# Last stage of a four-stage transformer: products, rounding, shift and row addition dealt out anew among VectorE, ScalarE and GpSimd

### What is the reference?

```python
def _act_fake_quant(x, clip_factor):
    scale = jax.nn.sigmoid(clip_factor) * jnp.max(jnp.abs(x)) / QMAX      # QMAX = 127
    return jnp.clip(_ste_round(x / scale), -QMAX - 1.0, QMAX) * scale     # one scale for the whole tensor

def _L1_ffn_ref(x, clip_x, clip_down, w_gate, w_up, w_down):              # w_gate, w_up: 704 x 256
    xq = _act_fake_quant(x, clip_x[0])                                    # weights: one scale per row
    gate = jnp.einsum('bsh,ih->bsi', xq, _weight_fake_quant(w_gate))
    up = jnp.einsum('bsh,ih->bsi', xq, _weight_fake_quant(w_up))
    h = _act_fake_quant(jax.nn.silu(gate) * up, clip_down[0])
    return jnp.einsum('bsi,hi->bsh', h, _weight_fake_quant(w_down))

x = x + _L1_ffn_ref(_layernorm(x), ...)
```

### What does the change do?

Units with an odd number make their product on GpSimd: ScalarE copies up out of PSUM with its scale (`up_sb`, two buffers) and TensorE may overwrite the PSUM buffer after that copy. The maximum of a unit follows one unit later on VectorE, and Silu has four buffers. In the down loop ScalarE rounds out of `h_sb` (four `hq` buffers), VectorE clips, GpSimd takes the constant off, and VectorE adds the rows, in each turn clip, addition of the tile three back, scaling of the tile two back.

```diff
 Q_LAST = FFQ - (Q_TILES - 1) * P
 ROUND = 1.5 * 2.0 ** 23
 QCOLS = 512
+HQ_RING = 4
+SILU_RING = 4
 Q_CHUNKS = [(at, min(QCOLS, TOKENS - at)) for at in range(0, TOKENS, QCOLS)]
 
 
...
         diag = sb("diag", [P, 2, P], F32)
         ones = sb("ones", [P, P], F32)
         down_row = sb("down_row", [P, DIM], F32)
-        silu_sb = sb("silu", [P, 2, QCOLS], F32)
-        hq = sb("hq", [P, 2, Q_TILES, P], F32)
+        silu_sb, up_sb = sb("silu", [P, SILU_RING, QCOLS], F32), sb("up", [P, 2, QCOLS], F32)
+        hq = sb("hq", [P, HQ_RING, Q_TILES, P], F32)
         hq16 = sb("hq16", [P, 2, Q_TILES, P], F16)
         out_sb = sb("out", [P, 2, DIM], F32)
         ident = sb("ident", [P, P], F32)
...
         q_ready, wq_ready = sem("q_ready"), sem("wq_ready")
         w_inv_ready, rounded, clipped, hq_rounded = (sem(s) for s in ("w_inv_ready", "rounded", "clipped", "hq_rounded"))
         t_full, t_done, yt_done, row_full = sem("t_full"), sem("t_done"), sem("yt_done"), sem("row_full")
-        scales_ready = sem("scales_ready")
+        scales_ready, up_done, pool_hid = sem("scales_ready"), sem("up_done"), sem("pool_hid")
         gu_full, silu_done, hid_done = sem("gu_full"), sem("silu_done"), sem("hid_done")
         hq_ready, hq16_ready, o_full, o_mul, o_done = (sem(s) for s in ("hq_ready", "hq16_ready", "o_full", "o_mul", "o_done"))
         stored = [sem(f"stored{i}") for i in range(2)]
...
         UNITS = [(f, c) for c in range(len(Q_CHUNKS)) for f in range(Q_TILES)]
 
         Q_PARTS = ((0, Q_TILES - 1, P), (Q_TILES - 1, Q_TILES, Q_LAST))
+
+        def on_pool(k):
+
+            return k % 2 == 1
+
+        def pool_units(k):
+
+            return sum(on_pool(i) for i in range(k + 1))
+
+        def wait_product(eng, k):
+
+            if on_pool(k):
+                eng.wait_ge(pool_hid, pool_units(k))
+            else:
+                eng.wait_ge(hid_done, k + 1 - pool_units(k))
 
         def tile_rows(f):
             return P if f < Q_TILES - 1 else Q_LAST
...
                 nc.gpsimd.tensor_scalar(gate, gate, ROUND + QMAX, ROUND - QMAX - 1.0, ALU.min, ALU.max).then_inc(clipped, 1)
                 pool.wait_ge(clipped, 1)
                 nc.gpsimd.tensor_scalar(w_q[:, 0, :, :].rearrange("p f d -> p (f d)"), gate, -ROUND, 1.0, ALU.add, ALU.mult).then_inc(wq_ready, 1)
-                for k in range(2):
+                def largest_of_all(k):
                     pool.wait_ge(part_ready, k + 1)
                     nc.gpsimd.partition_all_reduce(amax[:, k:k + 1], part[:, k:k + 1], P, bass.bass_isa.ReduceOp.max).then_inc(amax_ready, 1)
 
-                def add_rows(k):
-                    pool.wait_ge(o_mul, k + 1)
-                    nc.gpsimd.tensor_tensor(out_sb[:, k % 2, :], out_sb[:, k % 2, :], x_sb[:, k, :], ALU.add).then_inc(o_done, 1)
+                largest_of_all(0)
+                for k, (f, c) in enumerate(UNITS):
+                    rows, (at, cols) = tile_rows(f), Q_CHUNKS[c]
+                    if on_pool(k):
+                        pool.wait_ge(silu_done, k + 1)
+                        pool.wait_ge(up_done, pool_units(k))
+                        nc.gpsimd.tensor_tensor(h_sb[0:rows, f, at:at + cols], silu_sb[0:rows, k % SILU_RING, 0:cols], up_sb[0:rows, k // 2 % 2, 0:cols],
+                                                ALU.mult).then_inc(pool_hid, 1)
+                largest_of_all(1)
 
                 for k in range(TILES):
-                    add_rows(k)
+                    pool.wait_ge(hq_ready, k + 1)
+                    if k >= 2:
+                        pool.wait_ge(o_full, k - 1)
+                    for lo, hi, rows in Q_PARTS:
+                        last = nc.gpsimd.tensor_scalar(hq16[0:rows, k % 2, lo:hi, :], hq[0:rows, k % HQ_RING, lo:hi, :], -ROUND, 1.0,
+                                                       ALU.add, ALU.mult)
+                    last.then_inc(hq16_ready, 1)
 
             @block.scalar
             def _(act):
...
                 for k, (f, c) in enumerate(UNITS):
                     rows, cols = tile_rows(f), Q_CHUNKS[c][1]
                     act.wait_ge(gu_full, k + 1)
-                    if k >= 2:
-                        act.wait_ge(hid_done, k - 1)
-                    nc.scalar.activation(silu_sb[0:rows, k % 2, 0:cols], gate_ps[k % 2][0:rows, 0:cols], ACT.Silu,
+                    if k >= SILU_RING:
+                        wait_product(act, k - SILU_RING)
+                    nc.scalar.activation(silu_sb[0:rows, k % SILU_RING, 0:cols], gate_ps[k % 2][0:rows, 0:cols], ACT.Silu,
                                          scale=w_act[0:rows, f:f + 1]).then_inc(silu_done, 1)
+                    if on_pool(k):
+                        if k >= 4:
+                            wait_product(act, k - 4)
+                        nc.scalar.activation(up_sb[0:rows, k // 2 % 2, 0:cols], up_ps[k % 2][0:rows, 0:cols], ACT.Copy,
+                                             scale=w_act[0:rows, Q_TILES + f:Q_TILES + f + 1]).then_inc(up_done, 1)
+                act.wait_ge(scales_ready, 2)
                 for k in range(TILES):
-                    act.wait_ge(hq_ready, k + 1)
-                    if k >= 2:
-                        act.wait_ge(o_full, k - 1)
+                    if k >= HQ_RING:
+                        act.wait_ge(hq16_ready, k - HQ_RING + 1)
                     for lo, hi, rows in Q_PARTS:
-                        last = nc.scalar.activation(hq16[0:rows, k % 2, lo:hi, :], hq[0:rows, k % 2, lo:hi, :], ACT.Copy, bias=-ROUND)
-                    last.then_inc(hq16_ready, 1)
+                        last = nc.scalar.activation(hq[0:rows, k % HQ_RING, lo:hi, :], h_sb[0:rows, lo:hi, P * k:P * (k + 1)], ACT.Copy,
+                                                    scale=inv[0:rows, 1:2], bias=ROUND)
+                    last.then_inc(hq_rounded, 1)
 
             @block.vector
             def _(dve):
...
                 dve.wait_ge(q_ready, GROUPS)
 
 
+                step(nc.vector.memset(hmaxes[:, :], 0.0))
+
+                def largest(k):
+                    f, c = UNITS[k]
+                    rows, (at, cols) = tile_rows(f), Q_CHUNKS[c]
+                    wait_product(dve, k)
+                    return nc.vector.tensor_reduce(hmaxes[0:rows, k:k + 1], h_sb[0:rows, f, at:at + cols], AX.X, ALU.max,
+                                                   apply_absolute_value=True)
+
                 for k, (f, c) in enumerate(UNITS):
                     rows, (at, cols) = tile_rows(f), Q_CHUNKS[c]
-                    dve.wait_ge(silu_done, k + 1)
-                    nc.vector.scalar_tensor_tensor(h_sb[0:rows, f, at:at + cols], up_ps[k % 2][0:rows, 0:cols],
-                                                   w_act[0:rows, Q_TILES + f:Q_TILES + f + 1], silu_sb[0:rows, k % 2, 0:cols],
-                                                   ALU.mult, ALU.mult).then_inc(hid_done, 1)
-                    if k == 0:
-                        step(nc.vector.memset(hmaxes[:, :], 0.0))
-                    dve.wait_ge(hid_done, k + 1)
-                    last = nc.vector.tensor_reduce(hmaxes[0:rows, k:k + 1], h_sb[0:rows, f, at:at + cols], AX.X, ALU.max,
-                                                   apply_absolute_value=True)
-                step(last)
+                    if not on_pool(k):
+                        dve.wait_ge(silu_done, k + 1)
+                        nc.vector.scalar_tensor_tensor(h_sb[0:rows, f, at:at + cols], up_ps[k % 2][0:rows, 0:cols],
+                                                       w_act[0:rows, Q_TILES + f:Q_TILES + f + 1], silu_sb[0:rows, k % SILU_RING, 0:cols],
+                                                       ALU.mult, ALU.mult).then_inc(hid_done, 1)
+                    if k >= 1:
+                        largest(k - 1)
+                step(largest(len(UNITS) - 1))
                 nc.vector.tensor_reduce(part[:, 1:2], hmaxes[:, :], AX.X, ALU.max).then_inc(part_ready, 1)
                 activation_scale(1)
 
...
                         dve.wait_ge(stored[k % 2], 16 * (k // 2))
                     nc.vector.tensor_tensor(out_sb[:, k % 2, :], y_ps[k % 2][:, 0:DIM], down_row[:, :], ALU.mult).then_inc(o_mul, 1)
 
+                def add_rows(k):
+                    dve.wait_ge(o_mul, k + 1)
+                    nc.vector.tensor_tensor(out_sb[:, k % 2, :], out_sb[:, k % 2, :], x_sb[:, k, :], ALU.add).then_inc(o_done, 1)
+
                 for k in range(TILES):
-                    if k >= 2:
-                        dve.wait_ge(hq16_ready, k - 1)
-                    for lo, hi, rows in Q_PARTS:
-                        last = nc.vector.tensor_scalar(hq[0:rows, k % 2, lo:hi, :], h_sb[0:rows, lo:hi, P * k:P * (k + 1)],
-                                                       inv[0:rows, 1:2], ROUND, ALU.mult, ALU.add)
-                    last.then_inc(hq_rounded, 1)
                     dve.wait_ge(hq_rounded, k + 1)
                     for lo, hi, rows in Q_PARTS:
```

(17 more changed lines are left out.)

### Where does the old version spend its time?

How to read it: one execution, slowest core, us unless ns; L and a number is a source line. 1 busy time by engine, 2 the same in 40 slices (tenths; PEclk the granted TensorE clock), 3 DMA queues, 4 the chain that set the end, 5 groups by cost and what they waited for, 6 DMA issues and landing times. The chain is left out here.

```text
span 3530.8 us, 78984 instructions
## 1 busy us (share of the span) xinstructions
PE 2854.7 (81%) x25545; PEld 1853.3 (52%) x25546; DVE 1967.3 (56%) x5006; ACT 1596.0 (45%) x4199; POOL 1087.2 (31%) x1909
## 2 busy tenths in 40 slices
PE   6998998998998810888888768888888888889646
PEld 3655665665666510555555525555555555555412
DVE  4666666666666557222222246666666566666598
ACT  4455454454555432333333335455455455555333
POOL 3333333333333200222222134333334333333212
PEclk9999999999999955889999859999999999999875
DMA  2000000000000063000000160000000000000201
GB/s 72 16 19 13 14 18 13 16 17 13 20 13 15 5 202 117 25 25 24 25 25 25 33 203 13 16 18 13 14 18 13 14 18 13 13 16 12 67 0 38
DMA packets 80231, 111.62 MB, mean 32 GB/s; under 512 B 9067, under 2 KB 66363, under 8 KB 79627
## 3 DMA queue, kind: packets, MB, share of 16 engines
q1 hardware_dynamic: 74666, 95.48, 8.7%
q0 software_dynamic: 5472, 14.95, 1.3%
HBM read 86.54 MB, written 23.86 MB: 31 GB/s over the span
## 5 line engine op out<-in xcount | busy, mean ns | idle before, releaser
L326 POOL TENSOR_SCALAR att_probs<-att_probs,att_rinv 100x361 f32<-100x361 f32 x1024 | 577.0, 576 | 1343.2 <-DVE att_rinv L532 1340.1
L538 DVE COPY att_pt<-att_ptps 128x300 f32<-128x300 f32 x1024 | 433.1, 464 | 335.6 <-PE att_ptps L697 334.5
L432 ACT ACTIVATE att_probs<-att_masked,att_negmax 100x361 f32<-100x361 f32 x512 | 301.5, 590 | 467.4 <-DVE att_negmax L524 467.4
L432 ACT ACTIVATE att_probs<-att_score,att_negmax 100x361 f32<-100x361 f32 x512 | 283.1, 558 | 393.5 <-DVE att_negmax L527 393.5
L524 DVE CUSTOM_DVE_ANT_0 att_masked<-att_score,att_maskb 100x361 f32<-100x361 f32 x512 | 252.7, 532 | 244.7 <-PE att_score L688 241.7
L715 PE MATMUL att_av<-att_pt,att_v 128*64 128x100 f32 (+1 forms) x6144 | 379.0, 258 | 3.0 <-DVE att_pt L538 2.8
L527 DVE TENSOR_REDUCE att_negmax<-att_score 100x2 f32<-100x722 f32 x256 | 231.8, 905 | 227.4 <-PE att_score L688 227.3
L648 PE MATMUL att_ring<-att_c_hi,att_wkv_hi 128*128 128x361 f16 x512 | 170.0, 332 | 230.4 <-DVE att_k_lo L508 205.6
L697 PE MATMUL att_ptps<-att_ident,att_probs 100*128 100x100 f32 x3072 | 352.8, 250 | 3.3 <-POOL att_probs L326 2.8
L715 PEld LDWEIGHTS att_av<-att_pt,att_v 128*64 128x64 f32 (+1 forms) x6144 | 278.5, 137 | 142.4 <-issue 136.6
L697 PEld LDWEIGHTS att_ptps<-att_ident,att_probs 100*128 100x128 f32 x3072 | 310.2, 141 | 54.5 <-POOL att_probs L326 6.2
(11 more groups left out here) (280 smaller groups left out, 6774.2 us busy)
## 6 DMA issues: line engine op xcount, KB each, us to landing
route_w_stage<-in_moe_w SPq DMA_DIRECT2D x64, 316.0 KB, 3.3
att_c_main<-in_ctx_main SPq DMA_DIRECT2D x64, 180.5 KB, 2.6
att_c_rem<-in_ctx_rem SPq DMA_DIRECT2D x64, 180.5 KB, 2.7
rows<-att_out SPq DMA_DIRECT2D x64, 100.0 KB
sum_y<-moe_y SPq DMA_DIRECT2D x10, 640.0 KB, 9.6
att_x<-in_x SPq DMA_DIRECT2D x32, 100.0 KB
route_x<-rows SPq DMA_DIRECT2D x5, 640.0 KB, 5.4
moe_xn<-route_xn SPq DMA_DIRECT2D x5, 640.0 KB, 3.8
```

The lines of the kernel that those rows point to most:

```text
L326: nc.gpsimd.tensor_scalar(probs[:, h % 4, 0:KEYS], probs[:, h % 4, 0:KEYS], rinv[:, h:h + 1], 1.0, ALU.mult, ALU.mult).then_inc(norm_done, 1)
L432: nc.scalar.activation(probs[:, h % 4, 0:KEYS], src, ACT.Exp, scale=sign, bias=negmax[:, h:h + 1], accum_out=rowsum[:, h:h + 1]).then_inc( ...
L538: nc.vector.tensor_copy(pt_sb[:, h % PT_RING, :], pt_ps[h % 2][:, 0:KEY_TILES * SEQ]).then_inc(pt_done, 1)
```

### What were the times without the change?

| | |
|---|---|
| median of three runs | 3535.58 us (3535.47 to 3536.03) |
| profiled execution: its time, its span | 3532.74 us, 3530.8 us |
| busy over the span: PE, DVE, ACT, POOL | 81%, 56%, 45%, 31% |
| gate/up loop: first to last product starts | 3408.62 to 3461.67 us |
| two products of the full-width loop, one after the other | start at 3426.59 and 3427.97 us |
| last maximum to the first rounding of the down loop | 3462.05 to 3466.82 us |
| two scalings of the down loop, two tiles apart | start at 3475.86 and 3480.55 us |
| last scaling, last row addition | start at 3527.41 and 3527.92 us |
| a store of the output, issue to landing, median | 1.7 us |
| granted TensorE clock, 3394 to 3450 us, 3465 to 3525 us | 0.90, 0.50 |

### What did the forecast say?

Bounds: the PSUM-buffer chain in the gate/up loop (some 1 us gained, half given back), the store in the down loop (25 x 0.67, nearly 17 us saved). With the down loop's start, 17 to 18 us less: 3518 us, range 3510 to 3530.

### What happened to the run time?

Change in run time: -0.4%.

The change takes 3523.01 us in the median of six runs (3518.97 to 3525.92), against 3535.81 us before (3535.10 to 3540.28, six runs): a ratio of 0.996, with a 95% interval of 0.9948 to 0.9973. It is 12.8 us faster.

The account below looks back on a forecast made before the run.

Parts of the forecast that it names:

- The pace of the down loop: Down loop: store two tiles back is the tightest chain, two turns about 1.45 + 1.9 us, 1.67 a tile against 2.34.
- the row given for it: Down loop: a profile row of GpSimd's shift, 1472 ns for 1536 columns, from which 1.2 to 1.3 us a tile was forecast.
- the chain of matmuls, Silu and product of the units that stay: Gate/up loop: two PSUM buffers hold same-parity units to 1.02 + 0.69 + 0.74 us and hand-offs, 2.75 us for two units.
- some 0.5 us of loss at the end of the gate/up loop: End of gate/up loop: the last unit's copy, GpSimd product and maximum give back half of some 1 us gained.
- a small gain at the start of the down loop: Start of down loop: rounding no longer waits for the row of scales; with it the sum is 17 to 18 us less.
- The way to the other side: Both loops: GpSimd and VectorE slow each other streaming from SBUF, product over 3.3 us, shift over 2.6, about 3550 us; slower 0.07.

### Why the prediction came near, and where it missed

The forecast was 3518 us, 17 to 18 us less; measured are 3523.0 us, 12.8 us less. In the traces the last stage, which holds all of the change, is 10.7 us shorter: 16.1 us less in the down loop, 1.6 in the gate/up loop and 0.4 at the end, against 0.6 us more ahead of the gate/up loop and 5.2 and 1.6 us more between the loops.

**The main cause is the down loop.** Rounding left VectorE for ScalarE and shift and row addition changed places, and a tile takes 1.674 us in place of 2.343: 16.06 us less from the first to the last scaling. With the down loop changed alone the kernel took 3520.6 us, and its last stage was 15.7 us shorter than before; with the gate/up loop changed alone it took 3538.2 us, where before takes 3536.0, and the stage was 4.2 us longer. How much of the 16 us is owed to each of the moves inside the down loop was not split further.

**The pace of the down loop: the mechanism was right, the number in part luck.** The prediction said that VectorE would need 1.45 us a tile, and that the store would be tighter, since the row addition comes one turn later and the scaling waits for the store two tiles back: 1.67 us. Measured are 1.674 us in the mean, and the chain that ended last goes through one store in two tiles (1.70 of 3.18 us). But an undisturbed round of it is 1.59 us a tile: the prediction added 1.45 us of VectorE's work and 1.9 us for the store with its hand-offs, where 1.40 and 1.78 us stand. The mean agrees because two stores took 2.41 and 3.11 us; with the down loop changed alone, where no store took over 2.02 us, it was 1.60 us. With four output buffers in place of two the loop fell to 1.465 us a tile, VectorE's own pace. That this is near 1.45 is luck too: clipping took 0.88 us a tile there where 0.62 was counted, and it fits only because the recorded times of VectorE's instructions, 1.70 us a tile in all, overlap. Single terms off the path: rounding on ScalarE takes 1.10 us where 0.94 was assumed. The shift takes 1.20 us as estimated, though the row given for it, 1472 ns for 1536 columns, makes 0.74 us of its 768 columns.

**The gate/up loop came out as worked out.** The prediction said that taking half of the products off VectorE would leave the chain of matmuls, Silu and product of the units that stay, and give about 1 us. Two units take 2.68 us in place of 2.75, and the loop is 1.6 us shorter, while VectorE's busy time in it fell by more than a quarter (from 51.2 us in 53 to 36.8 us in 52). A product of 512 columns on GpSimd takes 1.27 us where 1.45 was estimated; VectorE waits for one only at the end of the loop.

**The step that failed is the stretch between the loops.** The prediction counted some 0.5 us of loss at the end of the gate/up loop and a small gain at the start of the down loop, where rounding no longer waits for the row of scales. Measured are +5.2 us from the last maximum to the scale that is worked out from it, and +1.6 us from that scale to the first scaling of an output tile. GpSimd needs about 6 us to change from its ordinary instructions to the all-reduce across partitions, and about 7 us back. Before the change no ordinary instruction stood between the two all-reduces, and the change back was hidden in 8.68 us of waiting for the first output tile. With the products on GpSimd the changeover falls right behind the last product, when everyone waits for the maximum. With GpSimd's products ending at unit 30 in place of 42 the all-reduce was on time again and the kernel took 3519.9 us; with one addition of 0.24 us put ahead of the all-reduce in the kernel before, the all-reduce came 6.08 us after it. The second change, back to ordinary instructions, now lies ahead of the first shift, which starts 2.7 us after its tile is clipped; that this is the same cause is read from the trace (7.08 us of idle "issue" behind the all-reduce, 6.76 us with the down loop alone, and the same short record MODIFY_POOL_CONFIG ahead of either) and was not tried by itself. The trace before showed no price for either: ahead of its two all-reduces GpSimd sat idle for 12.3 and 79.9 us, waiting for data. The 0.6 us more ahead of the gate/up loop, where the first matmuls ran at a granted clock of 0.53 in place of 0.96, was not in the prediction either.

**The way to the other side showed only in part.** GpSimd and VectorE do slow each other: clipping takes 15.5 us in 50 instructions before, 17.8 with the change, and 21.9 with four output buffers, where all but the first three tiles are clipped beside GpSimd's shift. That is 0.62, 0.71 and 0.88 us a tile, far from the 2.6 us of shift or 3.3 us of product that would have eaten the gain.

### What carries over to other kernels?

Ask of work moved to GpSimd which kind of instruction stands next to it in that engine's order: a change from ordinary instructions to an all-reduce across partitions took about 6 us here, behind an addition of 0.24 us as behind 21 products, and cost nothing only where the engine had that much slack ahead of the result that others wait for (12.4 us with the products ended earlier). When the busiest engine of a loop is relieved, look for the chain of buffers right behind its pace; in the gate/up loop that left 1.6 us of gain, in the down loop the store through two buffers left 1.59 us a tile in an undisturbed round, 1.67 in the mean, where VectorE needs 1.47. A mean that meets the forecast can hide a disturbance: compare one undisturbed round of the chain as well. A gain in one loop and a loss beside it are told apart by changing each loop alone.

### What did the runs show of the hardware that was not expected?

GpSimd's changeover has no busy row in the profile and is shown as idle time that ended by "issue", behind a record of its sequencer of 0.1 us or less (MODIFY_POOL_CONFIG). It starts when the instruction ahead is through, not when the data come: that record stands 0.2 us behind the last product, also where the products ended 12.4 us ahead of the all-reduce and the slack hid the changeover whole. Clipping of 640 columns, 494 ns before, took 691 ns in the mean of 22 tiles with four output buffers, where GpSimd's shift ran beside it all the time. Which of the two gives way depends on the turn: in the change a clipping that began at 3489.53 us, just ahead of the shift's part of 128 columns, took 0.48 us, and that part 0.58 us, where it took 0.29 us one tile earlier. The Trainium skill (GPSIMD Engine Reference, section 8, Key points) says that GpSimd shares its SBUF interfaces with VectorE and that they contend when VectorE's instruction runs in a performance mode with two ports or has two SBUF inputs. The traces agree that the two contend, by these numbers; in which mode clipping runs they do not show.

TensorE's granted clock rose in the down loop without a gain for it (start and end, length, busy us of PE, PEld, DVE, ACT and POOL, then granted clock, DMA share, GB/s; the change):

```profile
...
3481.00:3521.00 40.00, 29.36 (x144) 14.21 (x142) 32.22 (x92) 21.74 (x40) 28.08 (x46) 0.75 0.24 80
...
```

It was 0.50, the 1.2 GHz level, in the slower loop before. The 0.75 is a mean over stretches at either level: 0.50 from 3496 to 3501 us and 1.00, the 2.4 GHz level, from 3506 to 3511 us, and two tiles took 3.1 to 3.4 us in both. In the 5 us ahead of the first of these stretches TensorE was busy for 2.69 us, in the 5 us ahead of the second for 4.70. At the start of the gate/up loop it went the other way: behind the same ten transposing matmuls (1.22 us before, 1.23 after) the first eight matmuls took 3.51 us at 0.53, near the 1.2 GHz level, against 1.95 us at 0.96 before. The first four, which the first unit needs, ended 0.8 us later, and the first product came 0.6 us later. It was so in all kernels but before and before with the small addition, also where the gate/up loop was unchanged (3.21 us at 0.59); what decides it stays open.
